# Attention step of a transformer block: bias add split by PSUM bank, turn buffers for a whole step, high and low parts of 768 columns

### What is the reference?

```python
qkv = layernorm(x) @ qkv_w + qkv_b                 # q, k, v of 12 heads
attn = q * scale @ k.T                              # 2304 x 2304 per head
rel_h = einsum('bhwc,hkc->bhwk', q, Rh)
rel_w = einsum('bhwc,wkc->bhwk', q, Rw)
attn = softmax(attn + rel_h[..., :, None] + rel_w[..., None, :])
x = x + (attn @ v) @ proj_w + proj_b
out = x + gelu(layernorm(x) @ mlp_w1 + mlp_b1) @ mlp_w2 + mlp_b2
```

### Which lines change?

The bias add becomes two operations, one for each score bank, each with its own semaphores and its own minimum in a column of its own; a small reduction finds the lowest of six every third step. A turn buffer (two banks) takes both key tiles of a step, in two sets that alternate by step; ScalarE's high part and VectorE's low part are each one operation of 768 columns instead of two of 384, in an order of columns that is put right when the output is copied out. The products with the values run two steps behind the turn instead of one, the fold goes to a free part of the turn bank, and the halves are copied in three pieces. On TensorE the order of a step is fold, turns, scores, products.

```diff
-        pT_hi = [n_.sb(f"pT_hi{i}", [P, CH], F32R) for i in range(6)]
-        pT_lo = [n_.sb(f"pT_lo{i}", [P, CH], F32R) for i in range(6)]
-        low = [n_.sb(f"low{i}", [P, 3]) for i in range(6)]
+        pT_hi = [n_.sb(f"pT_hi{i}", [P, 2, CH], F32R) for i in range(3)]
+        pT_lo = [n_.sb(f"pT_lo{i}", [P, 2, CH], F32R) for i in range(3)]
+        low = [n_.sb(f"low{i}", [P, 6]) for i in range(6)]
+        lowest = [n_.sb(f"lowest{i}", [P, 1]) for i in range(6)]
...
+        def turn_banks(g, s):
+            return turn_ps[(g + s + 1) % 2]
...
+                def score(g, p, s, r, i):
+                    qt, c = s // 3, s % 3
+                    rows, at = row_tiles[r], slice(qt * P, (qt + 1) * P)
+                    key = (g // NCH % 2) * TOK + (i // 2) * (TOK // 2) + c * CH
+                    if i == 0:
+                        wait(pe, added[r], 9 * g + s)
+                    last = pe.matmul(score_ps[:, r, 0:CH], qg[p][rows, i % 2, at], keys[rows, key:key + CH],
+                                     start=(i == 0), stop=(i == 2))
+                    if i == 2:
+                        last.then_inc(scored[r], 1)
+
+                def value(product, r, j):
+                    g2, p2, u = product
+                    rows, kt = row_tiles[r], 2 * u + j // 2
+                    part = (pT_hi, pT_lo)[j % 2][u % 3]
+                    last = pe.matmul(out_ps[:, r, 0:CH].rearrange("p (a c) -> p a c", a=2), values[rows, kt, :],
+                                     part[rows, :, j // 2 * WIDE:(j // 2 + 1) * WIDE],
+                                     start=(kt == 0 and j == 0), stop=(kt == TT - 1 and j == 3))
+                    if r == 1 and j == 3:
+                        last.then_inc(multiplied, 1)
+
+                def fold(g, p, s):
+                    t = s - 5
+                    pe.wait_ge(oT_done, 2 * (g - 1))
                     for a in range(2):
                         for r, rows in enumerate(row_tiles):
...
+                            last = pe.matmul(turn_banks(g, s)[:, r, CH:CH + HD], oT[p][rows, a, t * P:(t + 1) * P],
+                                             con["fold"][rows, :], start=(a == 0), stop=(a == 1))
+                    last.then_inc(folded, 1)
+
+                def turns(g, s, turn):
+                    g2, p2, u = turn
+                    for kt in (2 * u, 2 * u + 1):
+                        for t in range(3):
+                            for r, rows in enumerate(row_tiles):
+                                at = kt % 2 * WIDE + t * HD
+                                last = pe.transpose(turn_banks(g, s)[:, r, at:at + HD],
+                                                    probs[3 * p2 + t][rows, kt * P:(kt + 1) * P], con["ident"][rows, rows])
+                    last.then_inc(turned, 1)
 
                 def step(g, p, s):
...
+                    turn, product, more = earlier(g, p, s, 11), earlier(g, p, s, 13), not none(g)
+                    folds = s in (5, 6, 7) and not none(g - 2)
+                    if turn or folds:
+                        wait(pe, lo_done, min(9 * g + s - 12, 9 * GROUPS))
...
+                    if more:
+                        for i in range(3):
+                            for r in range(2):
+                                score(g, p, s, r, i)
+                    if product:
+                        wait(pe, oT_done, 2 * product[0])
+                        pe.wait_ge(lo_done, 9 * product[0] + product[2] + 1)
+                        for j in range(4):
+                            for r in range(2):
+                                value(product, r, j)
...
-                        v.wait_ge(scored, n + 1)
-                        v.tensor_tensor_reduce(
-                            out=probs[tile][:, c * KEYS:(c + 1) * KEYS].rearrange("p (a b) -> p a b", b=CH),
-                            in0=score_ps[:, :, 0:CH], in1=bias[c][:, :].rearrange("p (a b) -> p a b", b=CH),
-                            scale=1.0, scalar=low[tile][:, c - 1:c] if c else HIGHEST, op0=ALU.add, op1=ALU.min,
-                            accum_out=low[tile][:, c:c + 1]).then_inc(added, 1)
+                        for j in range(2):
+                            v.wait_ge(scored[j], n + 1)
+                            v.tensor_tensor_reduce(
+                                out=probs[tile][:, c * KEYS + j * CH:c * KEYS + (j + 1) * CH],
+                                in0=score_ps[:, j, 0:CH], in1=bias[c][:, j * CH:(j + 1) * CH],
+                                scale=1.0, scalar=HIGHEST, op0=ALU.add, op1=ALU.min,
+                                accum_out=low[tile][:, 2 * c + j:2 * c + j + 1]).then_inc(added[j], 1)
...
+                        v.tensor_tensor(pT_lo[u % 3][:, :, :], turn_banks(g, s)[:, :, 0:CH],
+                                        pT_hi[u % 3][:, :, :].bitcast(F32), ALU.subtract).then_inc(lo_done, 1)
+                    if c == 2 and not none(g):
+                        v.wait_ge(added[1], n + 1)
+                        v.tensor_reduce(lowest[tile][:, :], low[tile][:, :], axis=AX.X, op=ALU.min).then_inc(lowered, 1)
...
+                        act.activation(pT_hi[u % 3][:, :, :], turn_banks(g, s)[:, :, 0:CH], ACT.Copy).then_inc(hi_done, 1)
+                    if s in (5, 6, 7) and not none(g - 2):
+                        act.wait_ge(folded, 3 * (g - 2) + s - 4)
+                        wait(act, summed, g - 2)
+                        act.activation(halves[:, :, s - 5, :], turn_banks(g, s)[:, :, CH:CH + HD], ACT.Copy).then_inc(halved, 1)
+                    if s == 3 and not none(g - 2):
+                        act.wait_ge(multiplied, 9 * (g - 1))
                         wait(act, folded, 3 * (g - 3))
...
+                        for a in range(2):
+                            act.activation(oT[p][:, a, :].rearrange("p (t r i) -> p r t i", r=2, i=HD),
+                                           out_ps[:, a, 0:CH].rearrange("p (r t i) -> p r t i", r=2, i=HD),
+                                           ACT.Copy).then_inc(oT_done, 1)
```

More of the change, by code:

```diff
@@ L661, in phase_attention @@
         WIDE = CH // 2
-        fold_ps = turn_ps[1][:, :, WIDE:2 * WIDE].rearrange("p r (t d) -> p r t d", d=HD)
-        turned_half = [turn_ps[i][:, :, 0:WIDE].rearrange("p r (t i) -> p r t i", i=HD) for i in range(2)]
         row_tiles = [slice(0, HD), slice(HD, P)]
-        def in_token_order(tile):
-            return tile.rearrange("p (t r i) -> p r t i", r=2, i=HD)
+        def turn_banks(g, s):
+            return turn_ps[(g + s + 1) % 2]
         q_in, rel_in = front["q_in"], front["rel_in"]
@@ L672, in phase_attention @@
         v_in = [n_.sem(f"at_v_in{i}") for i in range(3)]
-        scored, added, biased = n_.sem("at_scored"), n_.sem("at_added"), n_.sem("at_biased")
-        exped = n_.sem("at_exped")
+        scored, added = ([n_.sem(f"at_{s}{i}") for i in range(2)] for s in ("scored", "added"))
+        biased, lowered, exped = n_.sem("at_biased"), n_.sem("at_lowered"), n_.sem("at_exped")
         turned, hi_done, lo_done = n_.sem("at_turned"), n_.sem("at_hi_done"), n_.sem("at_lo_done")
@@ L707, in load_group @@
                         return
-                    wait(sp, scored, 9 * (g - 1))
+                    wait(sp, scored[1], 9 * (g - 1))
                     wait(sp, biased, 9 * (g - 1))
@@ L713, in load_keys @@
                 def load_keys(h):
-                    wait(sp, scored, 9 * NCH * (h - 1))
+                    wait(sp, scored[1], 9 * NCH * (h - 1))
                     slot = (h % 2) * TOK
@@ L719, in load_values @@
                 def load_values(h, j):
-                    wait(sp, multiplied, TT * (NCH * h - 1) + 6 * (j + 1) if not isinstance(h, int) or h else 0)
+                    wait(sp, multiplied, 9 * (NCH * h - 1) + 3 * (j + 1) if not isinstance(h, int) or h else 0)
                     src = scr["v"][j * 6 * P:(j + 1) * 6 * P, ds(h, 1), :, :].rearrange("(t p) h a d -> p (t h) (a d)", p=P)
@@ L758, in _ @@
                     sp.wait_ge(o_out[s], 16 * (GROUPS // 2 - 1))
-                sp.wait_ge(added, 9 * GROUPS)
+                sp.wait_ge(added[1], 9 * GROUPS)
                 for t in range(2):
@@ L770, in weigh @@
                 def weigh(g, p):
-                    pool.wait_ge(halved, g - 1)
+                    pool.wait_ge(halved, 3 * (g - 1))
                     pool.wait_ge(inverted, 2 * g - 2)
@@ L789, in add_terms @@
                         pool.wait_ge(rel_in[p], 96 * (g // 2) + 96)
-                    wait(pool, added, n - 2)
+                    wait(pool, added[1], n - 2)
                     cols = relg[p][:, qt, GRID:2 * GRID].rearrange("p (a w) -> p a w", w=BW).unsqueeze(2)\
@@ L804, in _ @@
             def _(pe):
[L805 to L812, removed]
@@ L814, in fold @@
-                def fold(p, t):
+                def score(g, p, s, r, i):
[8 more added lines that the diff above has]
+                        last.then_inc(scored[r], 1)
@@ L815, in fold @@
```

(60 more changed lines are left out.)

### What does the profiler show before the change?

The page is one execution under the profiler, slowest core; times in us unless marked ns, Lnnn a source line. Parts: engine busy times, 40 slices in busy tenths (PEclk is TensorE's granted clock), DMA queues, the critical chain, the costliest instruction groups (busy, mean ns, idle before and its releaser), DMA issues. The chain is left out here.

```text
span 2940.0 us, 71160 instructions
## 1 busy us (share of the span) xinstructions
PE 2799.7 (95%) x27108; PEld 2577.9 (88%) x27108; DVE 1951.8 (66%) x3960; ACT 1632.8 (56%) x3516; POOL 1303.0 (44%) x1611
## 2 busy tenths in 40 slices
PE   6999996999999999999999999798999999999999
PEld 6999995878888888888888888688999999999999
DVE  7632225999999989999999999576444444443443
ACT  4433325988989889889989899543111111111110
POOL 3200006888888888888888788364000001000000
PEclk9999997999999999999999999999999999999999
DMA  5568774132121231221321211396210115210101
GB/s 163 185 192 251 233 232 124 37 69 65 40 63 46 59 69 46 54 67 37 69 64 41 63 46 35 123 298 228 95 49 33 48 48 193 80 48 32 48 17 49
DMA packets 274835, 274.98 MB, mean 94 GB/s; under 512 B 98241, under 2 KB 247233, under 8 KB 274433
## 3 DMA queue, kind: packets, MB, share of 16 engines
q1 hardware_dynamic: 265232, 229.99, 27.1%
q0 software_dynamic: 9328, 41.29, 4.5%
HBM read 172.36 MB, written 98.87 MB: 92 GB/s over the span
## 5 line engine op out<-in xcount | busy, mean ns | idle before, releaser
L796 POOL TENSOR_TENSOR pr_o<-rel 128x384 f32<-128x384 f32 x864 | 704.6, 840 | 122.8 <-DVE low L877 86.2
L889 DVE TENSOR_TENSOR pT_lo<-turn_ps,pT_hi 128x384 fp32r<-128x384 f32 x1296 | 680.5, 552 | 87.8 <-ACT halves L928 41.9
L919 ACT ACTIVATE pT_hi<-turn_ps 128x384 fp32r<-128x384 f32 x1296 | 617.4, 490 | 144.3 <-PE turn_ps L847 102.4
L937 ACT ACTIVATE probs<-probs,low 128x768 f32<-128x768 f32 x648 | 605.1, 934 | 16.1 <-DVE low L877 16.1
L863 PE MATMUL out_ps<-pT_hi,values 64*128 64x384 f32 x2592 | 554.7, 420 | 0.4 <-ACT oT L924 0.2
L847 PEld LDWEIGHTS turn_ps<-ident,probs 64*128 64x128 f32 x7776 | 431.5, 141 | 107.4 <-DVE pT_lo L889 53.6
L847 PE MATMUL turn_ps<-ident,probs 64*128 64x64 f32 x7776 | 462.9, 223 | 27.9 <-DMA values<-v_parts 13.9
L863 PE MATMUL out_ps<-pT_lo,values 64*128 64x384 f32 x2592 | 442.4, 333 | 0.0
L796 POOL TENSOR_TENSOR bias<-rel 128x384 f32<-128x384 f32 x432 | 353.9, 840 | 69.3 <-DVE low L877 69.3
L1381 ACT ACTIVATE pr_o<-ml_h_ps,ml_b 128x384 f32<-128x384 f32 x96 | 55.7, 582 | 498.2 <-PE ml_h_ps L1199 498.2
L1302 POOL COPY ml_b<-mlp_b 128x3 f32<-128x3 f32 x16 | 5.5, 345 | 676.1 <-ACT pr_o L1381 663.4
(11 more groups left out here) (145 smaller groups left out, 5530.2 us busy)
## 6 DMA issues: line engine op xcount, KB each, us to landing
qk_parts<-qkv_parts SPq DMA_DIRECT2D x72, 384.0 KB, 2.8
ml_raw<-in_w_up SPq DMA_DIRECT2D x16, 1152.0 KB, 6.0
ml_raw<-in_w_down SPq DMA_DIRECT2D x16, 1152.0 KB, 5.4
rel_q<-qk_parts POOLq DMA_DIRECT2D x48, 288.0 KB, 4.7
v_parts<-qkv_parts SPq DMA_DIRECT2D x36, 384.0 KB, 3.5
queries<-qk_parts SPq DMA_DIRECT2D x72, 192.0 KB, 3.5
keys<-qk_parts SPq DMA_DIRECT2D x48, 288.0 KB, 6.2
keys<-qk_parts SPq DMA_DIRECT2D x72, 192.0 KB, 3.5
```

Of the source, the lines that this page charges most:

```text
L796: last = pool.tensor_tensor(bias[c][:, half * CH:(half + 1) * CH].rearrange("p (a h w) -> p a h w", h=BH, w=BW), rows, cols, ALU.add)
L889: v.tensor_tensor(in_token_order(pT_lo[kt % 6][:, :]), turned_half[kt % 2], in_token_order(pT_hi[kt % 6][:, :].bitcast(F32)), ALU.subtract ...
L919: act.activation(in_token_order(pT_hi[kt % 6][:, :]), turned_half[kt % 2], ACT.Copy).then_inc(hi_done, 1)
L937: act.activation(at, at, ACT.Exp, scale=-1.0, bias=low[tile][:, 2:3], accum_out=sums[p2][:, qt, c:c + 1]).then_inc(exped, 1)
```

### What were the times without the change?

| | before |
|---|---|
| median time, us | 2947.08 |
| the profiled execution's own time, us | 2941.59 |
| its span, us | 2940.0 |
| TensorE busy | 2799.7 us, 95% |
| VectorE busy | 1951.8 us, 66% |
| ScalarE busy | 1632.8 us, 56% |
| GpSimd busy | 1303.0 us, 44% |
| granted TensorE clock, mean | 0.988 |

### What happened to the run time?

The kernel now needs 3.4% less time.

The changed kernel took 2846.48 us (median of 4 runs, 2843.5 to 2858.24) against 2948.14 us for the kernel before in the same comparison: a ratio of 0.966 (95% interval 0.963 to 0.969), 3.4% or about 100 us faster. The profiled execution is the slowest of the four, 2858.24 us, so its trace shows a little less of the gain than the medians do.

A forecast was written before the change was run, and what follows sets the result against it. An ordinary attention step stays near 2.03 us, set by add and scores, with VectorE nearly full; plus half of 0.12 us of waits, 2.09 us a step, 0.06 us less, times 648 = 37 us saved: 2910 us, range 2865 to 2960 us.

The forecast's parts named there:

- the ring of add and scores: Attention stage: bias add 0.94 us, 0.14 us to TensorE, scores 0.80 us, 0.15 us to next add; claimed to keep its length.
- the ordinary step: Attention step without a fold: 2.03 us before the change, claimed to stay near 2.03 us after it.
- the waits of the fold steps: VectorE's waits in attention steps with a fold: 0.12 us a step on average, half claimed to go, 37 us saved.
- The step that failed: Claim on add and scores in attention: adds 0.14 us longer, first score bank 0.13 us earlier, so still near 2.03 us.
- The price of a half: VectorE's split bias add: 0.40 us streaming plus 0.14 us fixed per half, 1.08 us for two, 0.14 us more.
- The lead of one product: TensorE's scores: first bank starts and ends one product of six earlier, 0.80 / 6 = 0.13 us.
- VectorE's work: VectorE per attention step: 1.08 us adds, 0.87 us merged subtraction, 0.05 us tiny minimum, about 2.00 us, plus 0.03 us sums.
- The other side: Slower case, chance 0.20: halves pay accumulator read and start in full; VectorE needs 2.20 us a step, time 2980 us.

### Why was the prediction wrong: the split opens the ring of add and scores?

The prediction had the right direction and the wrong mechanism: 2910 us, in a range of 2865 to 2960 us, against a measured 2846.48 us. It kept the ordinary step at 2.03 us and took 37 us from the waits of the fold steps. In fact the ordinary step fell to 1.87 us, and that is most of the gain: with the two score banks handed over together again, 77 of the 100 us were gone.

**The main cause.** Before, an ordinary step was the time around a ring: the add of a step (0.94 us), 0.14 us to TensorE, 0.80 us of scores, 0.15 us to the next add: 2.03 us, while VectorE had work for about 1.9 us. After the change the first half of the add frees bank 0, so TensorE issues one product of bank 0 before the second half is done. When that is done, bank 0 needs 0.62 us and not 0.80 us. With two halves of 0.48 us the ring is 0.96 + 0.14 + 0.62 + 0.15 = 1.87 us. VectorE's own work is 0.96 + 0.87 = 1.83 us, and 1.89 us in every third step, with the small minimum. The two limits lie side by side, and the trace has steps of 1.87 us and, with the small minimum, of 1.88 to 1.89 us. The proof is in two waits: with the operations of the changed kernel untouched but both banks handed over together, the kernel took 2923.12 us, 77 us more, and its step was 2.07 us again. With TensorE's wait alone joined it took 2911.27 us, a ratio to the kernel before of 0.9858 against 0.966, so most of it (2.0 of 2.6 points) is TensorE's early first product and not VectorE's early first half.

**The step that failed** said that the ring "stays near 2.03 us": 0.14 us more for the adds, 0.13 us less for the first bank. Both terms were mis-sized; measured they are 0.02 us more and 0.18 us less, and the ring shrinks by 0.16 us:

- *The price of a half.* It was put at 0.40 us of streaming and 0.14 us fixed, 1.08 us for two. Measured from start to start it is 0.48 us, 0.96 us for two, hence 0.08 us fixed and only 0.02 us more than the one add. The estimate took the 0.94 us of an add that reads the last minimum as its operand; without that operand an add of 768 columns has a mean of 948 ns instead of 1011 to 1014 ns and takes 0.89 us in a row (in the kernel before from 1314.05 until the read of its minimum starts at 1314.94), and the halves do without it. Against that add, two halves cost 0.07 us more, one more fixed part. The Trainium skill, "VectorE: DVE Perf Modes", section "The TRN2 errata", gives VectorE, at 0.96 GHz, 120 + columns cycles for an operation that reads PSUM in none of its faster modes. By it (an estimate) a half takes 525 ns and a whole 925 ns, and two halves 0.125 us more. The single durations here agree roughly (553 and 948 ns), but they are not the cost in a row: the next half starts after 0.48 us, before the last one's recorded 0.55 us are over.
- *The lead of one product.* It was put at a sixth of 0.80 us, 0.13 us. It is 0.18 us (0.80 to 0.62 us), and most of it exists only because of the early start: where TensorE waited for both halves, bank 0 was done only 0.04 us before bank 1, and VectorE could start 0.90 us after the first product against 0.97 us with the banks joined. Reckoning a bank's completion by counting products is wrong where two row tiles run in parallel.

**VectorE's work** was put at 2.03 us a step. It is 1.83 us, and 1.89 us with the small minimum: 0.12 us less for the halves, and the small minimum, 0.15 us long, delays the next operation by about 0.06 us every third step, 0.02 us a step instead of 0.05.

**The waits of the fold steps** were to be halved, from 0.12 to 0.06 us a step. The waits themselves fell by more: in front of the low part VectorE stood 19.3 us in 300 us before (0.14 us a step) and stands 6.1 us now (0.04 us a step), nearly all of it 0.34 us for the high part in one fold step of each group. The surplus of the mean step over the ordinary one stayed all the same, at 0.12 us (1.99 less 1.87), and it was never the fold's alone. In the same 300 us before, TensorE stood 4.8 us, in three waits, for the transfer of the values, 0.03 us a step. The changed kernel still has these waits: over the attention stage they come to 22.9 us in 11 waits, against 17.3 us in 11 before. And in the fold steps TensorE now works without a recorded gap, with 2.04 us from one fold to the next (1304.13 to 1306.17), more than the ring.

Seen alone, the mechanism is right: with the add whole and all the rest of the change in place, VectorE's waits in front of the low part fell from 19.3 to 0.2 us in 300 us, and the kernel took 2904.76 us, a ratio of 0.986 and so 41 us less than before (2945.26 us in that comparison). That this is close to the 37 us forecast is partly luck: the waits went whole and not by half, and the ordinary step rose to 2.05 us. With the ring open VectorE is faster, and the fold steps show again.

**What neither part does alone.** The split alone, put into the kernel before, gave a ratio of 0.992: its ordinary step is already 1.89 us, but 19.4 us of waits in 300 us in front of the low part stayed, and the fold steps took up to 2.4 us. The other parts alone gave 0.986. Together they give 0.966, a larger gain than the 0.978 that the two ratios multiply to. The delay of two steps between turn and product is a condition: with one step the kernel took 3013.09 us, 1.0213 times the kernel before, because TensorE stood before the products until the whole step's low part had landed. The merged low part is worth little: with it in two operations the kernel took 2859.2 us, a ratio of 0.9676, which the intervals do not tell from the changed kernel's 0.966.

**The other side** that the prediction named, a VectorE that pays the start and the accumulator read of each half in full and so needs 2.20 us a step, was off by the same term, the fixed cost of a half: two halves take 0.96 us. The prediction gave no working for the 2.20 us.

**What stays open.** The parts of the rest were not run one by one (the high part in one operation, the fold in a free part of the bank, the order of work on TensorE), so how the 1.4% divides among them is not shown. Nor was it tried whether a longer lead, two products of bank 0 ahead, would bring more, or what an earlier transfer of the values would give back of the 22.9 us.

### What carries over to other kernels?

Where one buffer of two PSUM banks goes round between two engines, write the ring out with its hand-over times and compare it with the work of the busier engine: if the ring is the longer, hand the banks over one at a time, on the producer's side first, so that it can start before the consumer is done. Take the price of a smaller operation from starts in a row, not from its duration or from the sum of busy times. Larger pieces between engines need more distance between them: change the size of the buffer and the delay together, and expect the second bottleneck (here the fold steps) to show once the first is gone.

### What did the runs show of the hardware that I had not expected?

- Adds with a minimum of 384 columns out of PSUM follow each other at 0.48 us although each is recorded with 0.55 us, and the read of the minimum between them (0.08 us) adds nothing that shows: a subtraction of 384 columns without such a read takes 0.47 us in a row.
- The operand that carries the last minimum costs about 0.06 us an operation: means of 1018 against 958 ns for 768 columns in the run with the add whole, and 0.94 against 0.89 us in a row in the kernel before.
- TensorE's two row tiles can be a product apart. In the changed kernel a score product of one row tile starts among the last transposes of the other (1312.44 and 1312.47), which all stand before it in the program, and the score group behind it ends one product earlier in that tile. The Trainium skill, "TensorEngine Tiling (Array Packing)", section "Key Properties", says that different tiles can run in parallel; the trace agrees, with starts 0.03 us apart.
